# Paged attention on one core: four of the sixteen key pages of each half move from SyncE's queue to GpSimd's

## Chip, cores and metric

One core of a Trainium2 chip runs the whole program. The metric is the device time of one execution in microseconds (us), the median of several runs. The engines are TensorE (PE), VectorE (DVE), ScalarE (ACT), GpSimd (POOL) and SyncE (SP); SyncE only issues transfers here.

## What is computed

The program is a chain of a paged attention, a second small attention, a long convolution and a feed-forward layer, over 32 sequences of 32 tokens. The change lies in the paged attention, which is, cut to what matters:

```python
B, S, D, HQ, HK = 32, 32, 128, 32, 8
PAGES, PSIZE, NPP = 64, 32, 16
kc = k_cache[block_table].reshape(bsz, L, HK, D)        # 16 pages of 32 keys: L = 512
vc = v_cache[block_table].reshape(bsz, L, HK, D)
k_all = jnp.concatenate([kc, k], axis=1)                # and the 32 own keys
v_all = jnp.concatenate([vc, v], axis=1)
scores = jnp.einsum('bqhd,bkhd->bhqk', q, k_all) * SCALE
scores = jnp.where(valid[:, None, None, :], scores, -1e+30)
probs = jax.nn.softmax(scores, axis=-1)
o = jnp.einsum('bhqk,bkhd->bqhd', probs, v_all)
```

All of it is in 32-bit floats.

## The kernel before, in words

`project_all` makes queries, keys and values and stores them to DRAM (`q_dram`, `k_dram`, `v_dram`). `attend_pages` then runs over 32 batches. Each batch has two halves of four key heads, so there are 64 halves, numbered 0 to 63 here; each engine walks them in the same order, 16 heads to a loop iteration.

For each head, TensorE computes the scores of 4 x 32 query rows against 544 keys in two matrix products (L758 and L759), VectorE masks them and takes the row maximum (L911), ScalarE does the exponentials (L771), VectorE normalises (L887 to L891), TensorE transposes the probabilities (L825), ScalarE copies them back (L933), and TensorE multiplies them with the values (L839). The steps of several heads overlap: beside the scores of head j, TensorE does the transpose of head j - 2 and the product of head j - 3. The own keys' probabilities of a half are transposed together (L830) and multiplied with the own values in one product (L845), which closes the half.

The keys of a half lie in one of two slots of the tile `gathered_keys` (`m.kg`): sixteen pages of 64 KB and one block of own keys. Before the first scores of a half, `scores` (L748) waits for three counters: the queries (`q_in`), the pages (`k_in`) and the own keys (`own_k_in`).

Three queues fill the tiles:

- SyncE (`sync`, L780): for each half it reads the sixteen page places into registers (`page_places`, L246 and L248), waits until the scores of the half before the last are all done, which frees the slot (`scored`), adds one to a counter (`apart`, L125) and issues sixteen page loads (`load_pages`, L254). The pages of batch 0 are loaded earlier, during the projection.
- GpSimd (`gpsimd`, L797; `batch`, L802): for each half it waits for the same `scored`, issues the own keys (`load_own_keys`, L240) and one half of the queries of the next batch (`load_queries`, L235), then waits until the closing product L845 of the half before the last is done (`group_summed`), copies the row numbers (`gather_rows`, L260), issues four indirect gathers of value rows (`gather_block`, L275) and the own values (`load_own_values`, L281).
- On both engines the order is the order of the program.

Transfers issued by SyncE show in the trace under `hardware_dynamic`, those issued by GpSimd under `software_dynamic`.

Of the kernel before, what the change touches and what calls it, by code (L numbers as in the profile page):

```python
# [15 lines left out]
P = 128  # L16
B, S, DM = 32, 32, 512
# [4 lines left out]
HQ, HK, D = 32, 8, 128  # L22
REP = HQ // HK
PAGES, PSIZE, NPP = 64, 32, 16
L = NPP * PSIZE
LA = L + S
PAGE_BYTES = (HK // 2) * PSIZE * D * 4
# [94 lines left out]
def apart(eng, m):  # L122


    eng.sem_inc(m.passed, 1)  # L125


def build(nc, t):

    ctx = ExitStack()  # L130
    with ctx:
# [44 lines left out]
        projection = project_all(nc, t, m)  # L176
        m.big = sbuf("big", [P, HQ * TOK])
        attention = attend_pages(nc, t, m)
        with nc.Block() as block:
            @block.sync  # L180
# [52 lines left out]
def load_queries(sp, m, n, slot, half):  # L233
    cols = HQ * S // 2
    sp.dma_start(m.qb[:, (2 * slot + half) * cols:(2 * slot + half + 1) * cols],  # L235
                 m.q_dram[bass.ds(n, 1), :, half * cols:(half + 1) * cols].rearrange("o p n -> p (o n)")).then_inc(m.q_in[slot][half], 16)


def load_own_keys(sp, m, n, half):
    sp.dma_start(m.kg[:, half, NPP, :, :].rearrange("p h k -> p (h k)"),  # L240
                 m.k_dram[half, bass.ds(n, 1), :, :].rearrange("o p n -> p (o n)")).then_inc(m.own_k_in[half], 16)


def page_places(sp, m, regs, n, half):

    sp.reg_load(regs, m.places[half * S:half * S + 1, bass.ds(n * NPP, NPP)])  # L246
    first, last = half * PAGES * PAGE_BYTES, (half * PAGES + PAGES - 1) * PAGE_BYTES
    return [sp.snap(r, min_val=first, max_val=last) for r in regs]  # L248


def load_pages(sp, t, m, places, half):
    cache = t["kT"].rearrange("c a p n -> (c a p n)").bitcast(U8)
    for g, place in enumerate(places):
        sp.dma_start(m.kg[:, half, g, :, :].rearrange("p h k -> p (h k)").bitcast(U8),  # L254
                     cache[bass.ds(place, PAGE_BYTES)].rearrange("(p n) -> p n", p=P)).then_inc(m.k_in[half], 16)


def gather_rows(nc, pool, m, hb, n, half):
# [26 lines left out]
def gather_values(nc, pool, t, m, hb, n, half):  # L285
    gather_rows(nc, pool, m, hb, n, half)
    apart(pool, m)
    for k in range(KT):
        gather_block(pool, t, m, half, k)
    load_own_values(pool, m, n, half)  # L290


def project_all(nc, t, m):
# [75 lines left out]
    def sync(sp):  # L369
# [18 lines left out]
        for u in range(VU):  # L388
            if u == TILES:

                sp.wait_ge(x_low_ready, TILES)
                sp.wait_ge(places_ready, 2)
                load_pages(sp, t, m, page_places(sp, m, regs, 0, 0), 0)
            if u == TILES + 4:
                load_pages(sp, t, m, page_places(sp, m, regs, 0, 1), 1)
            if u % TILES == 1:
                c = u // TILES + 2
                sp.wait_ge(w_low_ready, KT * (c - 1))
                load_weights(c, c % 2)
            sp.wait_ge(released, u + 1 + LEAD)  # L400
            for b in range(BPT):
                sp.dma_start(m.v_dram[u // TILES, (u % TILES) * BPT + b, :, :, :].rearrange("h s d -> s h d"),
                             stage_v[b * S:(b + 1) * S, u % RING, :].rearrange("s (h d) -> s h d", h=HALF)).then_inc(v_out[u % RING], 16)
# [293 lines left out]
def attend_pages(nc, t, m):  # L697

    sem = m.sem
    kg, k_in, v_in, q_in = m.kg, m.k_in, m.v_in, m.q_in  # L700
# [29 lines left out]
    K_DMAS, V_DMAS = 16 * NPP, 16 * (KT + 1)  # L730

    FIRST = (NPP + 2) // 2

    def scores_bank(j):

        o = (j % 2) * 1024 + 512 - FIRST * PSIZE
        return m.psum[:, o:o + LA]
# [10 lines left out]
    def scores(pe, it, j, first):  # L748
        u, slot, h = PER * it + j, (j // HALF) % 2, j % HALF
        if j % HALF == 0:  # L750
            pe.wait_ge(q_in[(j // HK) % 2][slot], 16 * it + 16)
            pe.wait_ge(k_in[slot], (2 * it + j // HK) * K_DMAS + K_DMAS)
            pe.wait_ge(m.own_k_in[slot], (2 * it + j // HK) * 16 + 16)
        if not first:
            pe.wait_ge(maxed, u + 1 - 2 + LEAD)
        lhs = q_t[:, (j // HK) % 2, j % HK, :]
        first = FIRST * PSIZE
        nc.tensor.matmul(scores_bank(j)[:, 0:first], lhs, kg[:, slot, 0:FIRST, h, :], start=True, stop=True)  # L758
        nc.tensor.matmul(scores_bank(j)[:, first:LA], lhs, kg[:, slot, FIRST:NPP + 1, h, :], start=True, stop=True).then_inc(scored, 1)  # L759

    def first_scores(pe, j):
        if j == 0:
            for s in (scored, p_turned, summed, own_turned, group_summed):
                pe.sem_inc(s, LEAD)
        pe.wait_ge(m.released, m.released_all - 2 + 2 * j + LEAD)
        scores(pe, 0, j, True)
# [11 lines left out]
        exponentials(act, j, j)  # L778

    def sync(sp):  # L780
        regs = [sp.alloc_register(f"page{i}") for i in range(NPP)]

        def keys(n):

            for half in range(2):
                places = page_places(sp, m, regs, n, half)
                sp.wait_ge(scored, (2 * n + half) * HALF - HALF + LEAD)
                apart(sp, m)
                load_pages(sp, t, m, places, half)

        with sp.Fori(1, B) as n:
            keys(n)

        for i in range(2):
            sp.dma_start(m.wo_raw[:, i, :], t["wo"][i, :, :]).then_inc(m.wo_in[i], 16)

    def gpsimd(pool):  # L797
        gather_values(nc, pool, t, m, 1, 0, 1)
        for done in m.q_out:
            pool.wait_ge(done, m.q_out_all)  # L800

        def batch(n, next_slot):  # L802

            for half in range(2):
                pool.wait_ge(scored, (2 * n + half) * HALF - HALF + LEAD)
                load_own_keys(pool, m, n, half)
                if next_slot is not None:
                    load_queries(pool, m, n + 1, next_slot, half)
                pool.wait_ge(group_summed, 2 * n + half - 1 + LEAD)
                gather_values(nc, pool, t, m, 2 * n + half, n, half)  # L810

        batch(1, 0)
        with pool.Fori(1, ITERS - 1) as it:
            batch(2 * it, 1)
            batch(2 * it + 1, 0)
        batch(B - 2, 1)
        batch(B - 1, None)

    def tensor(pe):
# [28 lines left out]
        def iteration(it, first):  # L848
            for j in range(PER):
                if not (first and j < 2):  # L850
                    scores(pe, it, j, False)
                if first and j == 2:
                    pe.wait_ge(m.staged, m.staged_all - 3 + LEAD)
                if first and j == 3:
                    pe.wait_ge(m.staged, m.staged_all + LEAD)
                if not (first and j < 2):
                    turn(PER * it + j - 2, (j - 2) % PER)
                if j % HALF == 1 and not (first and j < 5):
                    turn_own(GPI * it + (j - 5) // HALF, (j - 5) // HALF % GPI)
                if not (first and j < 3):  # L860
                    output(it if j >= 3 else it - 1, PER * it + j - 3, (j - 3) % PER)
                if j % HALF == 2 and not (first and j < 6):
                    output_own(GPI * it + (j - 6) // HALF, (j - 6) // HALF % GPI)
# [98 lines left out]

    e = Plan()
    e.sync, e.gpsimd, e.scalar, e.vector, e.tensor = sync, gpsimd, scalar, vector, tensor
    e.first_scores, e.first_exponentials = first_scores, first_exponentials
    return e
# [1003 lines left out]
```

## Time and profile before

| What | Value |
|---|---|
| Median of 3 runs | 1426.99 us (1426.96 to 1427.58) |
| Profiled execution, its own time | 1432.45 us |
| Span of the profiled execution | 1430.7 us |
| TensorE, matrix products, busy | 1364.0 us, 95% |
| VectorE busy | 952.5 us, 67% |
| ScalarE busy | 823.8 us, 58% |
| GpSimd busy | 757.3 us, 53% |
| TensorE's granted clock, mean over the span | 0.99 of full |
| Transfers of SyncE's queue | 138.89 MB, 33.3% of the 16 DMA engines' span |
| Transfers of GpSimd's queue | 93.20 MB, 21.4% of the 16 DMA engines' span |

The attention stage runs from about 313 us to 983 us of the span. The profile describes one execution, slightly longer than the median; its span excludes what lies around the program's instructions. Busy time counts instructions that compute, and GpSimd's gathers; the register work of sequencers (marked q, as POOLq or SPq) is not in it. In the rows below, what stands in brackets is the idle time of the engine just before and what ended it; "issue" there means that nothing the profile shows ended it.

### The profile page before, as it was taken

The page shows a single profiled execution, that of the slowest core. Times are in us where ns is not written, and L with a number is a line of the kernel's source. Part 1 is how long each engine was busy: PE and PEld are TensorE (multiplying, and loading weights), DVE is VectorE, ACT ScalarE, POOL GpSimd, SP SyncE. Part 2 cuts the span into 40 slices and gives each one's busy share as a digit, 9 for nine tenths or more (in the row PEclk, how much of TensorE's full clock was granted, in tenths as well). Part 3 has the DMA queues.
Part 4 walks back from the last instruction along what each step waited for, and adds up shares of the span by engine and source line. Part 5 has one row for each costly group of instructions (what it writes and reads, how often), then busy time and mean ns, then how long its engine had stood idle before and what let it go on. Part 6 is the DMA issues. An engine that isn't in the chain of part 4 may idle for free. (4 is left out here: it accounts for less than half of the span.)

```text
span 1430.7 us, 30587 instructions
## 1 busy us (share of the span) xinstructions
PE 1364.0 (95%) x8343; PEld 1100.2 (77%) x8343; DVE 952.5 (67%) x2564; ACT 823.8 (58%) x2130; POOL 757.3 (53%) x970
## 2 busy tenths in 40 slices
PE   7999999999999999999999999998989998999998
PEld 5778888877888888888888888887868875565656
DVE  4687888876666776767667766766980007888627
ACT  4588989985555666656555655655422224555432
POOL 1187777795555655556555655553856641222021
PEclk9999999999999999999999999999999999999999
DMA  7543343357778787888788787874112150000372
GB/s 228 148 139 112 113 136 112 115 146 227 225 225 243 232 256 231 246 237 246 232 238 246 232 253 228 245 231 114 52 31 58 44 213 3 15 15 12 128 237 59
DMA packets 249435, 232.61 MB, mean 163 GB/s; under 512 B 30160, under 2 KB 210544, under 8 KB 247600
## 3 DMA queue, kind: packets, MB, share of 16 engines
q1 hardware_dynamic: 219088, 138.89, 33.3%
q0 software_dynamic: 30304, 93.20, 21.4%
q8 instruction: 21, 0.34, 0.1%
q14 instruction: 22, 0.18, 0.0%
HBM read 202.53 MB, written 29.44 MB: 162 GB/s over the span
## 5 line engine op out<-in xcount | busy, mean ns | idle before, releaser
L275 POOL DMA_INDIRECT gathered_values<-in_v,idx_now x256 | 261.1, 1020 | 113.9 <-issue 58.2
L911 DVE CUSTOM_DVE_ANT_0 wk<-psum,wk 128x544 f32<-128x544 f32 x256 | 185.6, 725 | 187.3 <-PE psum L759 179.7
L933 ACT ACTIVATE wk<-psum 128x512 f32<-128x512 f32 x256 | 152.9, 597 | 244.0 <-PE psum L825 244.0
L839 PE MATMUL psum<-wk,gathered_values 128*128 128x128 f32 x2048 | 271.9, 276 | 2.0 <-ACT wk L933 1.3
L839 PEld LDWEIGHTS psum<-wk,gathered_values 128*128 128x128 f32 x2048 | 249.6, 192 | 3.2 <-ACT wk L933 1.7
L442 POOL TENSOR_SCALAR roped<-raw,wk 128x128 f32<-128x128 f32 x320 | 195.3, 628 | 95.8 <-DVE raw L624 95.4
L771 ACT ACTIVATE wk<-wk,small 128x544 f32<-128x544 f32 x256 | 191.6, 748 | 26.8 <-DVE small L915 2.9
L758 PE MATMUL psum<-gathered_keys,qb 128*128 128x288 f32 x512 | 170.8, 415 | 16.5 <-DMA gathered_keys<-in_kT 8.7
L655 PE MATMUL psum<-w_high,x_high 128*128 128x512 f32 x384 | 158.3, 412 | 9.7 <-DVE w_low L565 9.7
L825 PE MATMUL psum<-ident,wk 128*128 128x128 f32 x1024 | 154.8, 274 | 0.4 <-DVE wk L891 0.3
L759 PE MATMUL psum<-gathered_keys,qb 128*128 128x256 f32 x512 | 152.7, 380 | 0.0
L657 PE MATMUL psum<-w_high,x_low 128*128 128x512 f32 x384 | 151.5, 395 | 0.0
L656 PE MATMUL psum<-w_low,x_high 128*128 128x512 f32 x384 | 151.5, 394 | 0.0
L825 PEld LDWEIGHTS psum<-ident,wk 128*128 128x128 f32 x1024 | 125.2, 141 | 30.8 <-DVE wk L891 6.3
L891 DVE TENSOR_SCALAR wk<-wk,small 128x512 f32<-128x512 f32 x256 | 126.9, 496 | 0.0
L758 PEld LDWEIGHTS psum<-gathered_keys,qb 128*128 128x128 f32 x512 | 82.3, 191 | 53.5 <-issue 52.7
L759 PEld LDWEIGHTS psum<-gathered_keys,qb 128*128 128x128 f32 x512 | 97.4, 190 | 26.9
L1051 POOL TENSOR_TENSOR out_low<-big,out_high 128x1024 fp32r<-128x1024 f32 x30 | 74.6, 2487 | 55.6 <-ACT out_high L1206 55.6
L260 POOL COPY idx_now<-idx 128x4 int32 (+1 forms) x64 | 11.9, 186 | 169.0 <-PE psum L845 169.0
L519 ACT ACTIVATE junk<-raw 128x128 f32<-128x128 f32 x320 | 95.2, 299 | 2.5
L655 PEld LDWEIGHTS psum<-w_high,x_high 128*128 128x128 f32 x384 | 72.9, 190 | 23.6 <-issue 6.8
L1073 PE MATMUL psum<-out_high,wo_high 128*128 128x512 f32 x256 | 80.6, 396 | 9.1 <-POOL wo_low L1055 5.2
(258 smaller groups left out, 2539.0 us busy)
## 6 DMA issues: line engine op xcount, KB each, us to landing
gathered_keys<-in_kT SPq DMA_DIRECT2D x1024, 64.0 KB
q_dram<-stage_q SPq DMA_DIRECT2D x64, 256.0 KB, 2.3
qb<-q_dram POOLq DMA_DIRECT2D x64, 256.0 KB
gathered_values<-in_w SPq DMA_DIRECT2D x11, 1024.0 KB, 5.4
wo_raw<-in_wo SPq DMA_DIRECT2D x32, 256.0 KB, 2.6
big<-lag_dram SPq DMA_DIRECT2D x32, 256.0 KB, 5.8
v_dram<-stage_v SPq DMA_DIRECT2D x64, 64.0 KB, 2.1
k_dram<-stage_q SPq DMA_DIRECT2D x16, 256.0 KB, 2.4
```

The source lines that it names most:

```text
L275: pool.indirect_dma_start(out=value_block(m, half, k), out_offset=None, in_=t["v"].rearrange("a g k n -> (a g k) n"), in_offset=bass.Indir ...
L442: ins = nc.gpsimd.tensor_scalar(roped[:, g, h * P:(h + 1) * P], raw[:, g, h * P:(h + 1) * P], rinv[:, 4 * g + h:4 * g + h + 1], 1.0, ALU.m ...
L655: nc.tensor.matmul(out, exact(x_high[:, tile, xk]), exact(w_high[:, slot, wk_]), start=(k == 0), stop=False)
L656: nc.tensor.matmul(out, exact(x_high[:, tile, xk]), exact(w_low[:, slot, wk_]), start=False, stop=False)
L657: ins = nc.tensor.matmul(out, exact(x_low[:, tile, xk]), exact(w_high[:, slot, wk_]), start=False, stop=(k == KT - 1))
L758: nc.tensor.matmul(scores_bank(j)[:, 0:first], lhs, kg[:, slot, 0:FIRST, h, :], start=True, stop=True)
L759: nc.tensor.matmul(scores_bank(j)[:, first:LA], lhs, kg[:, slot, FIRST:NPP + 1, h, :], start=True, stop=True).then_inc(scored, 1)
L771: nc.scalar.activation(probs[:, j % 4, :], masked[:, j % 2, :], ACT.Exp, bias=bias[:, j % 4:j % 4 + 1], scale=SCALE, accum_out=row_sum[:, ...
L825: ins = nc.tensor.transpose(turned_bank()[:, k * P:(k + 1) * P], probs[:, j % 4, k * P:(k + 1) * P], m.ident)
L839: ins = nc.tensor.matmul(out_bank(j // HALF)[:, r * P:(r + 1) * P], value_block(m, slot, k)[:, r * D:(r + 1) * D], probs_t[:, j % 2, k * P ...
L911: nc.vector.tensor_tensor_reduce(out=masked[:, j % 2, :], in0=scores_bank(j), in1=mask[:, j // HK, :], scale=1.0, scalar=-3.0e38, op0=ALU. ...
L933: nc.scalar.activation(probs_t[:, j % 2, :], turned_bank(), ACT.Copy).then_inc(p_copied, 1)
```

## The change

SyncE issues the first twelve pages of each half, GpSimd the last four, just ahead of the own keys. GpSimd reads their four places into registers of its own after the loads of the half before. The four loads count on the own keys' semaphore, so that `scores` waits for 12 x 16 on the one and 5 x 16 on the other for each half after the first of each slot. The pages of batch 0 are loaded as before, all sixteen by SyncE. Sizes, addresses and destinations of the transfers stay.

```diff
-def page_places(sp, m, regs, n, half):
+def page_places(sp, m, regs, n, half, first=0):
-    sp.reg_load(regs, m.places[half * S:half * S + 1, bass.ds(n * NPP, NPP)])
+    sp.reg_load(regs, m.places[half * S:half * S + 1, bass.ds(n * NPP + first, len(regs))])
...
-def load_pages(sp, t, m, places, half):
+def load_pages(sp, t, m, places, half, first=0):
     cache = t["kT"].rearrange("c a p n -> (c a p n)").bitcast(U8)
-    for g, place in enumerate(places):
+    for g, place in enumerate(places, first):
         sp.dma_start(m.kg[:, half, g, :, :].rearrange("p h k -> p (h k)").bitcast(U8),
-                     cache[bass.ds(place, PAGE_BYTES)].rearrange("(p n) -> p n", p=P)).then_inc(m.k_in[half], 16)
+                     cache[bass.ds(place, PAGE_BYTES)].rearrange("(p n) -> p n", p=P)).then_inc((m.own_k_in if first else m.k_in)[half], 16)
...
+    BY_POOL = 4
...
-            pe.wait_ge(k_in[slot], (2 * it + j // HK) * K_DMAS + K_DMAS)
-            pe.wait_ge(m.own_k_in[slot], (2 * it + j // HK) * 16 + 16)
+            pe.wait_ge(k_in[slot], (2 * it + j // HK) * (K_DMAS - 16 * BY_POOL) + K_DMAS)
+            pe.wait_ge(m.own_k_in[slot], (2 * it + j // HK) * 16 * (1 + BY_POOL) + 16)
...
     def sync(sp):
-        regs = [sp.alloc_register(f"page{i}") for i in range(NPP)]
+        regs = [sp.alloc_register(f"page{i}") for i in range(NPP - BY_POOL)]
...
+        regs = [pool.alloc_register(f"late_page{i}") for i in range(BY_POOL)]
+
         def batch(n, next_slot):

             for half in range(2):
+                places = page_places(pool, m, regs, n, half, NPP - BY_POOL)
                 pool.wait_ge(scored, (2 * n + half) * HALF - HALF + LEAD)
+                apart(pool, m)
+                load_pages(pool, t, m, places, half, NPP - BY_POOL)
                 load_own_keys(pool, m, n, half)
                 if next_slot is not None:
                     load_queries(pool, m, n + 1, next_slot, half)
```

In GpSimd's loop of `batch`, one half stood like this before, from the own keys (`k_dram` holds them) to the own values (`v_dram`):

```order
L240 DMA gathered_keys<-k_dram 128x128
L235 ISA
L235 DMA qb<-q_dram 128x512
L809 REGISTER_ALU
L260 ISA
L260 COPY idx_now<-idx 128x4
L261 REGISTER_ALU
L275 DMA gathered_values<-in_v,idx_now 128x512 x4
L281 DMA gathered_values<-v_dram 128x128
```

In the changed kernel the same loop has, between the own values of one half and the copy of the next (`in_kT` is the key cache):

```order
L281 DMA gathered_values<-v_dram 128x128
L246 ISA
L246 TENSOR_LOAD places
L248 ISA
L254 DMA gathered_keys<-in_kT 128x512 x4
L240 ISA
L240 DMA gathered_keys<-k_dram 128x128
L235 ISA
L235 DMA qb<-q_dram 128x512
L815 REGISTER_ALU
L260 ISA
L260 COPY idx_now<-idx 128x4
```

The register load and four page loads came in between the own values and the own keys; the gathers keep their place. In SyncE's loop of `keys` the first half of a batch shows the difference:

```order
 L246 TENSOR_LOAD places
 L248 ISA x2
-L787 REGISTER_ALU
-L254 DMA gathered_keys<-in_kT 128x512 x16
+L254 DMA gathered_keys<-in_kT 128x512 x12
```

Twelve page loads are left of sixteen, and nothing else moved on that queue.

## Rows read from the trace of the kernel before

**Rows 1.** Page, part 1: busy us (share of the span) xinstructions of each engine.

```profile
PE 1364.0 (95%) x8343; PEld 1100.2 (77%) x8343; DVE 952.5 (67%) x2564; ACT 823.8 (58%) x2130; POOL 757.3 (53%) x970
```

**Rows 2.** Timeline, TensorE, at the first L758 of five halves: start us, us, instruction.

```profile
335.98 0.72 PE L758 MATMUL psum<-gathered_keys,qb 128*128 128x288 f32 x2 [0.79 <-issue]
...
693.55 0.65 PE L758 MATMUL psum<-gathered_keys,qb 128*128 128x288 f32 x2
...
704.56 0.75 PE L758 MATMUL psum<-gathered_keys,qb 128*128 128x288 f32 x2 [0.75 <-issue]
...
714.62 0.65 PE L758 MATMUL psum<-gathered_keys,qb 128*128 128x288 f32 x2
...
973.78 0.65 PE L758 MATMUL psum<-gathered_keys,qb 128*128 128x288 f32 x2
```

**Rows 3.** DMA view, 703.2 to 704.4 us, then 713.0 to 714.4 us: packets by queue.

```profile
q1 hardware_dynamic: 298, 0.14, 45.4%
q0 software_dynamic: 1, 0.00, 0.0%
...
q1 hardware_dynamic: 55, 0.02, 5.8%
```

**Rows 4.** SyncE's queue: issues (702 to 710.15 us), lines L246 and L248, waits (400 to 960 us).

```profile
702.63 7.46 SPq L254 DMA_DIRECT2D gathered_keys<-in_kT  x16
...
L246 SPq TENSOR_LOAD <-places x2: 968/973/978, 700.6 to 710.2; - x2
...
L248 SPq FUSED_REGOPS  x4: 161/174/186, 701.6 to 711.5; - x4
...
SPq L125 <- PE psum L759: 50.7, 53, 3.9
```

**Rows 5.** Timeline, GpSimd, 701 to 713 us: start us, us, instruction [idle before].

```profile
701.74 0.18 POOL L260 COPY idx_now<-idx 128x4 int32 x1 [2.32 <-PE psum L845]
702.74 1.01 POOL L275 DMA_INDIRECT gathered_values<-in_v,idx_now  x1 [0.82 <-POOL idx_now L260]
...
708.30 0.60 POOL L240 DMA_DIRECT2D gathered_keys<-k_dram  x1
708.86 0.58 POOL L235 DMA_DIRECT2D qb<-q_dram  x1
712.71 0.19 POOL L260 COPY idx_now<-idx 128x4 int32 x1 [3.27 <-PE psum L845]
```

**Rows 6.** Groups by line, GpSimd, 400 to 960 us; then L275 and L240 over the run (min/median/max ns).

```profile
L240 POOL DMA_DIRECT2D gathered_keys<-k_dram x54 | 34.3, 636 | 0.0
L260 POOL COPY idx_now<-idx 128x4 int32 (+1 forms) x53 | 9.8, 185 | 137.9 <-PE psum L845 137.9
...
L275 POOL DMA_INDIRECT gathered_values<-in_v,idx_now x256: 945/1008/1445, 301.1 to 976.6; - x128
...
L240 POOL DMA_DIRECT2D gathered_keys<-k_dram x64: 537/606/802, 286.6 to 968.3; - x64
```

**Rows 7.** Line L235, 704 to 708.5 us, operations of the GpSimd sequencer.

```profile
L235 POOLq MOVE qb<-q_dram x1: 29/29/29, 705.2 to 705.2; - x1
```

**Rows 8.** GpSimd and DMA view around an own-keys load that stands alone (software queue).

```profile
316.00 0.61 POOL L240 DMA_DIRECT2D gathered_keys<-k_dram  x1
...
q0 software_dynamic: 6, 0.01, 9.5%
...
q0 software_dynamic: 2, 0.00, 0.1%
```

**Rows 9.** DMA view, 708 to 713 us: share of the 16 engines by queue.

```profile
q0 software_dynamic: 327, 0.97, 52.6%
q1 hardware_dynamic: 1461, 0.67, 47.7%
```

**Rows 10.** DMA view, 400 to 960 us: packets, MB, share of the 16 engines.

```profile
q0 software_dynamic: 24890, 77.43, 44.9%
q1 hardware_dynamic: 123770, 56.38, 36.0%
```

## The prediction

> **What bounds the kernel now.** I read the page first, to find the bound engine, then a timeline of TensorE at the start of single halves, then the queues. The busy times make TensorE the bound engine overall [rows 1]; the change touches the attention stage alone, so the question is what TensorE waits for there. The order of work gives the beat: one half (four heads of one batch) begins with L758, and its first L758 is the one that waits for keys. There are 64 halves; the third (group 2) begins at 335.98 us and the last (group 63) at 973.78 [rows 2], 61 steps, so a step takes 637.8 / 61 = 10.46 us. Now look at three starts in a row there: 693.55, 704.56 with 0.75 us idle before it, 714.62 with none. The step without a wait is 10.06 us, the step with one 11.01. TensorE alone would thus need 61 x 10.06 = 613.7 us, and 637.8 - 613.7 = **24.1 us**, 0.40 a step, is what waits for keys cost. This is the most that the change can give back.
>
> Which load is the late one? In the last 1.2 us before the late start 298 packets are of the hardware queue, that is SyncE's pages, and one of the software queue [rows 3]; own keys and queries, which travel on that one, were in. Before the start that did not wait, the hardware queue had nearly fallen silent: 55 packets in 1.4 us. So SyncE's last pages end the wait. SyncE issues sixteen pages in 7.46 us, 0.47 us each, then reads the next places (0.97 us, and 2 x 0.17 us of register work), and only then waits for the scores that free the slot, 50.7 us in 53 halves, 0.96 us each [rows 4]. SyncE is not short of time as such; the slot comes free late and sixteen issues in a row end late.
>
> GpSimd's part of a half [rows 5]: the copy at 701.74, four gathers from 702.74, own values (L281), own keys (L240) at 708.30, queries (L235) until 709.44, then idle 3.27 us to the next copy at 712.71. One such chain is 709.44 - 701.74 = 7.70 us. Over 53 halves the idle time before the copy is 137.9 us, 2.60 us each [rows 6].
>
> **The change part by part.** (1) *SyncE loses four issues of sixteen.* 4 x 0.47 = 1.9 us earlier end of the pages, and a shorter register load, hidden before the wait. The late start was late by 0.75 us, so SyncE's pages no longer set it, even if the last page took 1 us longer from issue to landing than now. This term takes all 0.40 us of a step away: -24.1 us.
>
> (2) *GpSimd gains four page loads in each half of batches 1 to 31.* They have the shape of L240 (128 rows of 512 B at an address from a register), so I price them by it. Back to back, these loads begin 0.56 us apart (708.30, 708.86) [rows 5], so 4 x 0.57 = 2.3 us; by the mean duration of L240, 0.636 us, it is 2.5 us [rows 6]. The idle 2.60 us covers either as long as a step is 10.46 us. At a faster beat the cover goes: GpSimd's own work is 10.46 - 2.60 = 7.86 us, and with the pages 7.86 + 2.3 = **10.16 us**, with 2.5 us 10.40 us. So GpSimd becomes as long as TensorE's 10.06 us, with nothing spare for a slow gather; several slow ones are in that mean already.
>
> (3) *The register read on GpSimd* (L246, one L248) stands between L281 and the wait for scores. GpSimd's sequencer runs ahead: it did L235's register work at 705.2, while L235 itself began at 708.86 [rows 7]. It has 3 us in hand, and the read costs 0.97 us on SyncE [rows 4] plus 0.17. I take nothing; the bounds are nothing and 1.14 us a half (rival D). The wait for scores comes free a little after the copy, long before 708.3, so it holds nothing back.
>
> (4) *Own keys go out 2.3 us later*, at 710.6 instead of 708.30, because they stand behind the pages; the queries behind them are for the next batch and may be late. What does a load on this queue take to land? No row gives it, so I bound it from both sides. Alone: L240 was issued at 316.00, and its last data packets fall between 318.2 and 318.6: 2.6 us [rows 8]. Behind gathers: queries issued at 708.86 were through shortly before 713.0: 4.1 us [rows 3, 9]. Own keys would be in between 713.2 and 714.7. I take the middle, 713.95, since the backlog ahead of them is smaller than it was for the queries now: in 708 to 713 the two queues filled the engines (52.6% and 47.7%) [rows 9], and four of SyncE's pages will not be in that crowd. Without waits this half would start at 703.81 + 10.06 = 713.87. GpSimd's chain hangs on the own-probabilities product (L845) in the half before the previous start, so a delay is shared by two halves: 0.1 us late is 0.04 us a step, 10.10 us; the late end, 0.8 us, gives 10.06 + 0.42 = 10.48 us.
>
> (5) *The bytes* are the same, and they travel on the other queue. Over 560 us the software queue moved 77.43 MB for 44.9% of the engines and the hardware queue 56.38 MB for 36.0% [rows 10]: 3.25 against 3.58 us a MB. The moved 0.26 MB costs 0.85 instead of 0.94 us: nothing either way.
>
> What ends the wait after the change is then not SyncE but the tail of GpSimd's chain: (2) says 10.16 to 10.40 us a step, (4) 10.06 to 10.48. I take **10.25 us**: above the 10.16 because the two come together and a slow gather now passes straight on to the own keys (the slowest took 1.45 us against 1.01 [rows 6]). Sum: 61 x (10.25 - 10.46) = -12.8 us, and as the first two halves gain nothing, -12.5. The profiled execution took 1432.45 us for a span of 1430.7 and becomes 1420.0; the median of the runs, 5.5 us below it, becomes 1426.99 - 12.5 = **1414.5 us**. A measurement of this kernel tells about 0.2%, 2.9 us, from no change.
>
> The Trainium skill has a rule against this change, in "DMA: Bandwidth & Descriptors", section "Issuing engines are not separate DMA queues": loads started by different engines share the same 16 DMA engines, so that starting them on several saves the sequencer's issue time and nothing else. By it the sum could hold no more than the 1.9 us of issue in (1), which is enough here; taken strictly, where transfers bind, it gives rival C.
>
> **The rivals.** *B, everything comes back.* Own keys land after 2.6 us, GpSimd keeps up, and each step is 10.06 us: 1426.99 - 24.1 = 1402.9. For it: the lone load [rows 8]. Against: 10.16 us of GpSimd work does not fit into 10.06. Chance 0.18.
>
> *C, transfers bind.* The queues are one pool of engines that is full from 708 to 713 [rows 9]. If SyncE's pages were late because of that crowd, moving them within it changes who is last, and own keys arrive as late as the pages did: 10.48 us by (4), hence 1427 within 3. Against: the mean share of both queues is 81% [rows 10], and the engines nearly fell silent (5.8%) before the start at 714.62. Chance 0.15.
>
> *D, GpSimd's chain gets longer than a step is now.* The register read at the end of its gathers stops the run-ahead, so its 0.97 + 0.17 us and the 0.8 us that a first gather shows after a stop (0.82 idle [rows 5]) are spent in the open: 10.16 + 1.14 = 11.3 us with the read alone, 12.1 with both. It decides from 10.46 - 10.16 = 0.3 us a half on. 61 x (11.3 - 10.46) = +51 us, 1478; 61 x 1.66 = +101, 1528, with both. A mild form is a page at 0.802 us, the slowest L240 [rows 6]: 7.86 + 3.2 = 11.06, +37 us. Against: the run-ahead [rows 7], and L240 at 0.56 us apart. Chance 0.20.
>
> **How the numbers follow.** The forecast (steps of 10.12 to 10.40 us, 1406 to 1423) has 0.47. The range goes from B's 1402 to 1436, where a step of 10.61 us ends: the 10.48 of (4) and 0.13 more, for the 2.5 us of (2) in place of 2.3. Nearly all of D lies above it. Faster by over 0.2%: forecast 0.47 and B 0.18, 0.65; within: C, nearly all, 0.14; slower: D and the rest of C, 0.21.
>
> **What would show it.** In the changed profile: SyncE's pages x12 in some 5.6 us; GpSimd's chain from copy to queries about 10.0 us and the idle time before the copy (L260) down from 2.60 to a few tenths; before a late start packets of the software queue instead of the hardware queue; steps between first L758 of a half near 10.25 us. Idle time of 1 us or more between L281 and the first page on GpSimd would show D; steps of 10.46 us with software packets last, C. I am wrong if GpSimd idles for over 1 us a half and the step has not shrunk, for then neither (1) nor (2) was what held it.

## The result, and the profile after

| | Before | Changed |
|---|---|---|
| Median of 4 runs | 1427.17 us (1426.96 to 1427.58) | 1411.24 us (1409.65 to 1415.09) |
| Profiled execution, its own time | 1432.45 us | 1409.65 us |
| Span of the profiled execution | 1430.7 us | 1407.8 us |
| Ratio | | 0.9884, 95% interval 0.9868 to 0.9901 |

The changed kernel is 15.9 us faster by the medians, 1.2%. The two profiles show a larger gain, 22.9 us of span, because the profiled execution of the kernel before took 5.3 us more than its median and that of the changed kernel is the fastest of its four, 1.6 us below.

The page's span and part 1:

```profile
span 1407.8 us, 30712 instructions
...
PE 1356.7 (96%) x8343; PEld 1097.2 (78%) x8343; DVE 954.0 (68%) x2564; ACT 823.5 (58%) x2130; POOL 881.4 (63%) x1219
```

GpSimd's instructions rise by 249 and its busy time by 124 us [rows 1]: of its transfers the page counts the added page loads as well, as it did own keys before.

The timeline of TensorE at the first L759 of six halves (L759 is the former L758; columns are start us, us, instruction, and idle time before it):

```profile
311.38 0.65 PE L759 MATMUL psum<-gathered_keys,qb 128*128 128x288 f32 x2
...
332.45 0.41 PE L759 MATMUL psum<-gathered_keys,qb 128*128 128x288 f32 x1
...
686.94 0.41 PE L759 MATMUL psum<-gathered_keys,qb 128*128 128x288 f32 x1
...
696.93 0.41 PE L759 MATMUL psum<-gathered_keys,qb 128*128 128x288 f32 x1
...
707.15 0.51 PE L759 MATMUL psum<-gathered_keys,qb 128*128 128x288 f32 x1
...
950.91 0.51 PE L759 MATMUL psum<-gathered_keys,qb 128*128 128x288 f32 x1 [0.85 <-DMA gathered_keys<-k_dram]
```

These rows answer to [rows 2]. Group 2 begins at 332.45, group 63 at 950.91, 618.46 us for 61 steps: 10.14 us instead of 10.46. 61 x 0.32 = 19.3 us of the 22.9 are here. Another 1.3 us is in the first two halves: from group 0, at 311.38, to group 2 took 21.07 us; before, group 0 began at 313.60 and that stretch took 22.38 us:

```profile
313.60 0.72 PE L758 MATMUL psum<-gathered_keys,qb 128*128 128x288 f32 x2
```

The other 2.2 us lie ahead of the attention stage, where the change does nothing; GpSimd's scaling of the projections (L442) took 0.63 us each before and 0.58 to 0.61 us in every later profile, whatever was changed in the kernel. So that part is the scatter between executions.

Over groups 2 to 63, idle time of more than 0.15 us stood before 26 of the 62 starts in the kernel before, 16.1 us in sum; in the changed kernel before 7 of them, 2.7 us, of which 0.85 us is the start of the last half. What TensorE waited for at L758 over 400 to 940 us, before, and at L759, after (waited for: us in total, times, longest):

```profile
PE psum L758 <- DMA gathered_keys<-in_kT: 6.1, 10, 2.0
PE psum L758 <- issue: 5.8, 12, 0.7
...
PE psum L759 <- DMA gathered_keys<-k_dram: 1.2, 5, 0.3
```

SyncE's queue, page issues of one half and the wait for the scores (line, releaser: us in total, times, longest), which answer to [rows 4]:

```profile
695.93 5.67 SPq L254 DMA_DIRECT2D gathered_keys<-in_kT  x12
...
SPq L125 <- PE psum L760: 163.5, 54, 3.6
```

Twelve issues take 5.67 us instead of 7.46, and SyncE now waits 163.5 / 54 = 3.03 us a half for the slot instead of 0.96. It ran out of work, but that alone does not say that its issues had been too late; the experiments come to that.

GpSimd's chain of one half, then the end of the next one (the idle time before it stands in brackets), which answer to [rows 5]:

```profile
691.00 0.59 POOL L281 DMA_DIRECT2D gathered_values<-v_dram  x1
691.56 2.29 POOL L254 DMA_DIRECT2D gathered_keys<-in_kT  x4
693.84 0.54 POOL L240 DMA_DIRECT2D gathered_keys<-k_dram  x1
694.36 0.54 POOL L235 DMA_DIRECT2D qb<-q_dram  x1
695.02 0.18 POOL L260 COPY idx_now<-idx 128x4 int32 x1
696.02 1.00 POOL L275 DMA_INDIRECT gathered_values<-in_v,idx_now  x1 [0.81 <-POOL idx_now L260]
...
704.36 0.56 POOL L235 DMA_DIRECT2D qb<-q_dram  x1
705.01 0.18 POOL L260 COPY idx_now<-idx 128x4 int32 x1
```

Own values end at 691.59 and the pages start at 691.56, without a gap: four in 2.29 us, own keys at 693.84, queries until 694.90, and the next copy at 695.02. The engine idles 0.12 us. One loop is 705.01 - 695.02 = 9.99 us, 0.1 us of it idle. Over 54 halves, and for the register read:

```profile
L254 POOL DMA_DIRECT2D gathered_keys<-in_kT x215 | 122.0, 586 | 0.0
L240 POOL DMA_DIRECT2D gathered_keys<-k_dram x54 | 30.2, 559 | 0.0
L260 POOL COPY idx_now<-idx 128x4 int32 (+1 forms) x54 | 9.9, 184 | 12.6 <-PE psum L851 9.9
...
L246 POOLq TENSOR_LOAD <-places x62: 317/329/537, 323.5 to 940.5; - x62
```

The idle time before the copy is 12.6 us, 0.23 us a half instead of 2.60 [rows 6]. The register read takes 0.33 us on GpSimd's sequencer and hides behind the gathers.

What comes last now shows in the DMA view of 695.0 to 696.7 us, just before the start at 696.93 (a start without idle time before it; the times of landing over all halves come after the experiments):

```profile
q0 software_dynamic: 120, 0.32, 63.5%
```

No packet of SyncE's queue is left in it; before the late start of [rows 3] there was almost nothing else. The shares of the engines over 400 to 940 us, which answer to [rows 10]:

```profile
q0 software_dynamic: 31580, 90.76, 55.2%
q1 hardware_dynamic: 91845, 41.84, 27.5%
```

The software queue rose from 44.9% to 55.2%, the hardware queue fell from 36.0% to 27.5%: 3.28 and 3.55 us a MB, the prices of before.

### The profile page after: what moved, and what is told of

The parts are those of the page before. It is cut to its first block and busy times, and to the rows that moved or that the text cites. A ratio compares the mean times of both kernels' runs of the same rounds, so it can differ in the third digit from the quotient of the medians.

```text
span 1407.8 us, 30712 instructions
## 1 busy us (share of the span) xinstructions
PE 1356.7 (96%) x8343; PEld 1097.2 (78%) x8343; DVE 954.0 (68%) x2564; ACT 823.5 (58%) x2130; POOL 881.4 (63%) x1219
## 5 line engine op out<-in xcount | busy, mean ns | idle before, releaser
L275 POOL DMA_INDIRECT gathered_values<-in_v,idx_now x256 | 260.7, 1018 | 109.8 <-issue 56.4
L442 POOL TENSOR_SCALAR roped<-raw,wk 128x128 f32<-128x128 f32 x320 | 184.8, 594 | 104.1 <-DVE raw L624 103.7
L772 ACT ACTIVATE wk<-wk,small 128x544 f32<-128x544 f32 x256 | 191.7, 749 | 27.5 <-DVE small L921 4.4
L759 PE MATMUL psum<-gathered_keys,qb 128*128 128x288 f32 x512 | 169.2, 412 | 3.5 <-DMA gathered_keys<-k_dram 2.7
L254 POOL DMA_DIRECT2D gathered_keys<-in_kT x248 | 140.2, 586 | 0.9 <-issue 0.9
L759 PEld LDWEIGHTS psum<-gathered_keys,qb 128*128 128x128 f32 x512 | 82.4, 191 | 37.2 <-issue 36.8
```

The costliest lines, as they stand in the source:

```text
L275: pool.indirect_dma_start(out=value_block(m, half, k), out_offset=None, in_=t["v"].rearrange("a g k n -> (a g k) n"), in_offset=bass.Indir ...
L442: ins = nc.gpsimd.tensor_scalar(roped[:, g, h * P:(h + 1) * P], raw[:, g, h * P:(h + 1) * P], rinv[:, 4 * g + h:4 * g + h + 1], 1.0, ALU.m ...
L772: nc.scalar.activation(probs[:, j % 4, :], masked[:, j % 2, :], ACT.Exp, bias=bias[:, j % 4:j % 4 + 1], scale=SCALE, accum_out=row_sum[:, ...
```

## The experiments

"Step" is (start of group 63 - start of group 2) / 61, read from each profile as above. It comes from one execution, and the profiled one can lie some us off its median: 5.3 us above it in the kernel before, 3.2 above in e7, 2.9 below in e5; 3 us are 0.05 us a step. Ratios are to the kernel before, run on the same chip; its median there was 1429.9 us for the first four runs, 1427.5 for the next four and 1424.0 for the last three, so kernels of different groups are compared by ratio or by step. e1, e2, e5 and e6 leave work out.

| Run | Median us | Ratio (95% interval) | Step us |
|---|---|---|---|
| Changed kernel | 1411.24 | 0.9884 (0.9868 to 0.9901) | 10.14 |
| e1 twelve pages only | 1403.63 | 0.9824 (0.979 to 0.9858) | 10.04 |
| e2 sixteen issues, four small | 1411.39 | 0.9874 (0.9841 to 0.9907) | 10.16 |
| e3 three pages on GpSimd | 1412.74 | 0.9889 (0.9855 to 0.9922) | 10.15 |
| e4 six pages on GpSimd | 1461.55 | 1.0227 (1.0193 to 1.0261) | 10.97 |
| e5 small queries, before | 1418.8 | 0.9938 (0.9922 to 0.9955) | 10.23 |
| e6 small queries, changed | 1408.7 | 0.9871 (0.9854 to 0.9887) | 10.11 |
| e7 queries by SyncE, 16 pages | 1415.53 | 0.9908 (0.9892 to 0.9925) | 10.26 |
| e8 queries by SyncE, 14 pages | 1425.43 | 0.9983 (0.9971 to 0.9996) | 10.38 |
| e9 two pages on GpSimd | 1410.91 | 0.9905 (0.9883 to 0.9927) | 10.14 |
| e10 five pages on GpSimd | 1431.77 | 1.0054 (1.0036 to 1.0071) | 10.48 |
| e11 own keys ahead of pages | 1409.34 | 0.9894 (0.9872 to 0.9916) | 10.13 |

### e1: twelve pages, and nothing in place of the other four

```diff
-            pe.wait_ge(k_in[slot], (2 * it + j // HK) * K_DMAS + K_DMAS)
+            pe.wait_ge(k_in[slot], (2 * it + j // HK) * (K_DMAS - 64) + K_DMAS)
...
-        regs = [sp.alloc_register(f"page{i}") for i in range(NPP)]
+        regs = [sp.alloc_register(f"page{i}") for i in range(12)]
```

> The kernel before, but of batches 1 to 31 only the first twelve pages of each half are loaded (by SyncE); the last four places of each slot keep what batch 0 put there, and GpSimd gets nothing. It tells what the four page loads cost where they went. My theory (SyncE's issues were late, GpSimd's chain is now the limit): TensorE's own pace in every step, 10.00 to 10.06 us, 1402 to 1406 us, some 6 to 9 us below the changed kernel. Rival (GpSimd's added loads cost nothing, TensorE is already the limit in the changed kernel): same as the changed kernel within 3 us, 1409 to 1413.

The first L758 of groups 2 and 63 (TensorE's timeline of this run):

```profile
333.06 0.41 PE L758 MATMUL psum<-gathered_keys,qb 128*128 128x288 f32 x1
...
945.66 0.41 PE L758 MATMUL psum<-gathered_keys,qb 128*128 128x288 f32 x1
```

612.60 / 61 = 10.04 us. The four loads, where they went, cost the changed kernel 0.10 us a step, 6 us; the theory's band is met. TensorE's own pace is thus at or a little below the 10.06 us that I read from one step.

### e2: sixteen issues, the last four of 8 KB

```diff
-def load_pages(sp, t, m, places, half):
+def load_pages(sp, t, m, places, half, whole=NPP):
     cache = t["kT"].rearrange("c a p n -> (c a p n)").bitcast(U8)
     for g, place in enumerate(places):
-        sp.dma_start(m.kg[:, half, g, :, :].rearrange("p h k -> p (h k)").bitcast(U8),
-                     cache[bass.ds(place, PAGE_BYTES)].rearrange("(p n) -> p n", p=P)).then_inc(m.k_in[half], 16)
+        rows = P if g < whole else 16
+        sp.dma_start(m.kg[0:rows, half, g, :, :].rearrange("p h k -> p (h k)").bitcast(U8),
+                     cache[bass.ds(place, PAGE_BYTES * rows // P)].rearrange("(p n) -> p n", p=rows)).then_inc(m.k_in[half], 16)
...
-                load_pages(sp, t, m, places, half)
+                load_pages(sp, t, m, places, half, 12)
```

> The kernel before, SyncE still issues sixteen page loads for each half, but in batches 1 to 31 the last four carry 16 of the 128 rows (8 KB instead of 64 KB); the rest of those pages is left out. It keeps the issue time of SyncE and takes away the bytes. Theory 'issue time' (sixteen issues in a row end 1.9 us too late, and a page lands some 3.9 us after its issue): the step stays near 10.46 us, 1422 to 1427 us. Rival 'crowd' (the shared DMA engines are full, bytes set the end): the step falls as with twelve pages, 1402 to 1410 us. In between (1411 to 1421) both have a share: the latency of the last page shrinks by part of a microsecond.

```profile
333.76 0.41 PE L759 MATMUL psum<-gathered_keys,qb 128*128 128x288 f32 x1
...
953.76 0.41 PE L759 MATMUL psum<-gathered_keys,qb 128*128 128x288 f32 x1
```

Above are the same two starts in this run: 620.00 / 61 = 10.16 us. SyncE still issues sixteen loads and the ratio is the changed kernel's, at the lower end of the expectation's middle case: both theories have a share. With the four issues kept, 0.29 of the 0.41 us a step between the kernel before and e1 are gone. This does not split the 0.41 us into a part for bytes and a part for issues: the wait ends as soon as the pages are early enough, by either way, and a small last page may also land sooner (the two are not told apart here). What it shows is that sixteen issues in a row do not by themselves make the wait, which is how I put it in the prediction; the bytes behind the issues count too.

### e3, e9, e10, e4: three, two, five and six pages on GpSimd

```diff
-    BY_POOL = 4
+    BY_POOL = 3
```

and 2, 5 and 6 in the other three runs.

> The changed kernel with three pages on GpSimd and thirteen on SyncE. Theory (GpSimd's chain and the own keys behind it set the step, SyncE's pages have 1.2 us to spare): chain 9.89 - 0.57 = 9.3 us, SyncE's pages 0.47 us later and still not last; the step goes to TensorE's pace of 10.00 to 10.06 us, 1403 to 1408 us. Rival (crowd on the engines, or TensorE already the limit): 1410 to 1413 us. If SyncE's pages come last again: above 1413 us.

> The changed kernel with six pages on GpSimd and ten on SyncE. Theory (GpSimd has 0.28 us left a half): chain 9.89 + 2 x 0.57 = 11.0 us, which becomes the step: 61 x (11.0 - 10.14) = +53 us, some 1464 us, with no idle time on GpSimd before the copy. Rival (only the landing of the own keys counts, and a delay is shared by two halves): step 10.14 + 0.57 = 10.7, some 1446 us, with idle time left on GpSimd.

> The changed kernel with two pages on GpSimd, fourteen on SyncE; queries stay on GpSimd, last. It is also the counterpart of the run with two pages and the queries on SyncE (1425). Theory 'crowd with an order' (what counts are the bytes served before the last key has landed; here the queries stand behind the own keys again): own keys no later than with three pages, SyncE's pages about level with them: step 10.15 to 10.30 us, 1411 to 1419 us, well below that counterpart. Rival (two pages on GpSimd are themselves what made that run slow): 1422 to 1427 us.

> The changed kernel with five pages on GpSimd, eleven on SyncE. Theory: GpSimd's chain is 9.89 + 0.56 = 10.45 us, above TensorE's pace, and is the step: 61 x (10.45 - 10.14) = +19 us, some 1430 us, idle time before the copy near nothing. Rival (GpSimd's chain can hide, only landings count): own keys 0.56 us later shared by two halves, less what SyncE frees: 1411 to 1420 us.

Six pages, GpSimd's chain of one half and the idle time before the copy over 49 halves:

```profile
700.83 0.71 POOL L281 DMA_DIRECT2D gathered_values<-v_dram  x1
701.53 3.42 POOL L254 DMA_DIRECT2D gathered_keys<-in_kT  x6
704.94 0.53 POOL L240 DMA_DIRECT2D gathered_keys<-k_dram  x1
705.46 0.54 POOL L235 DMA_DIRECT2D qb<-q_dram  x1
706.00 0.20 POOL L260 COPY idx_now<-idx 128x4 int32 x1
```

```profile
L260 POOL COPY idx_now<-idx 128x4 int32 x49 | 10.3, 210 | 0.0
```

The engine has no idle time at all, and the step is 10.97 us; with five pages it is 10.48 us with 0.4 us of idle time in 52 halves. Each page costs some 0.57 us of GpSimd. The fifth adds 0.34 us to the step, its price less the 0.23 us of idle time that was left, and the sixth 0.49 us. That is the bound of my term (2), and both runs came out as its theory said.

Three pages brought nothing, against what I expected: 1412.7 us and 10.15 us a step, though GpSimd then idles 40.6 / 54 = 0.75 us a half. It is where the rival of that expectation stood. Two pages gave 10.14 us (groups 2 and 63), with 70.9 / 54 = 1.31 us of idle time:

```profile
332.76 0.48 PE L759 MATMUL psum<-gathered_keys,qb 128*128 128x288 f32 x1
...
951.40 0.51 PE L759 MATMUL psum<-gathered_keys,qb 128*128 128x288 f32 x1 [0.38 <-DMA gathered_keys<-k_dram]
```

So from two to four pages it makes no difference. With two, own keys go out 1.05 us earlier in GpSimd's chain than with four, and land no earlier. The own keys' issue, and the start of their half, in the run with two pages:

```profile
704.88 0.54 POOL L240 DMA_DIRECT2D gathered_keys<-k_dram  x1
```

```profile
709.20 0.75 PE L759 MATMUL psum<-gathered_keys,qb 128*128 128x288 f32 x2
```

From issue to start 4.32 us; in the changed kernel it was 696.93 - 693.84 = 3.09 us. Neither start shows idle time of 0.15 us or more, but the landings say the same: the last count of the own keys' semaphore came 4.10 us after the issue here and 2.86 us after it there. That the rest of the time is spent on the shared engines is the likely reading; no run takes it apart.

### e5 and e6: a quarter of the queries' bytes

```diff
-def load_queries(sp, m, n, slot, half):
+def load_queries(sp, m, n, slot, half, part=1):
     cols = HQ * S // 2
-    sp.dma_start(m.qb[:, (2 * slot + half) * cols:(2 * slot + half + 1) * cols],
-                 m.q_dram[bass.ds(n, 1), :, half * cols:(half + 1) * cols].rearrange("o p n -> p (o n)")).then_inc(m.q_in[slot][half], 16)
+    sp.dma_start(m.qb[:, (2 * slot + half) * cols:(2 * slot + half) * cols + cols // part],
+                 m.q_dram[bass.ds(n, 1), :, half * cols:half * cols + cols // part].rearrange("o p n -> p (o n)")).then_inc(m.q_in[slot][half], 16)
...
-                    load_queries(pool, m, n + 1, next_slot, half)
+                    load_queries(pool, m, n + 1, next_slot, half, 4)
```

> The kernel before (sixteen pages on SyncE, none on GpSimd), but from batch 2 on each load of queries brings 128 of its 512 columns (64 KB instead of 256 KB); the rest of the queries is left out. No issue moves. Theory 'crowd with an order' (SyncE's pages are late because the software queue's bytes, the queries last among them, are served beside them): 0.2 MB fewer at some 3.25 us a MB is 0.6 us less before the pages have landed, shared by two halves: step 10.46 - 0.3 = 10.16 us, 1408 to 1414 us. Rival (my first reading: the sixteen issues in a row end too late): no change, 1424 to 1430 us.

> The changed kernel with the same cut of the queries (128 of 512 columns from batch 2 on, the rest left out). Theory (pages and own keys now go out ahead of the queries on the same queue, so the queries' bytes no longer delay them, and GpSimd's chain is as long as before): at most 2 us below the changed kernel, 1408 to 1413 us. Rival (every byte on the shared engines counts, wherever it stands): as large a gain as the same cut brings to the kernel before, 1396 to 1403 us.

In the kernel before, the cut took 0.22 us off a step (0.6% of the time) without touching an issue: the queries, which nobody waits for in that half, had been delaying SyncE's pages. I had expected 0.3 us and 1408 to 1414 us; the 1418.8 us lie between this band and the rival's 1424 to 1430, so the queries delay the pages, but by less than I thought. In the changed kernel, where pages and own keys stand ahead of the queries on the same queue, it took 0.03 us, and the ratios overlap (0.9871 and 0.9884).

### e7 and e8: SyncE issues the queries, behind its pages

```diff
+                if keys and i in (6, 9):
+                    sp.wait_ge(q_out[0], stored(PAIR * ITERS))
+                    for half in range(2):
+                        load_queries(sp, m, i // 9, i // 9, half)
...
-        def keys(n):
+        def keys(n, next_slot, wait_stores=False):
...
                 load_pages(sp, t, m, places, half)
...
+                if next_slot is not None:
+                    if wait_stores and half == 0:
+                        for done in m.q_out:
+                            sp.wait_ge(done, m.q_out_all)
+                    load_queries(sp, m, n + 1, next_slot, half)
...
                 load_own_keys(pool, m, n, half)
-                if next_slot is not None:
-                    load_queries(pool, m, n + 1, next_slot, half)
```

The loop over batches is written out in pairs, since the queries' slot alternates, and SyncE issues the queries of batches 0 and 1 among its last stores of the projection. e7 has all sixteen pages on SyncE, e8 fourteen there and two on GpSimd.

> The kernel before, all sixteen pages still on SyncE, but SyncE issues the queries too, behind the pages of the half (those of batches 0 and 1 during the projection's last stores); GpSimd keeps own keys, gathers and own values. No byte and no page moves, the queries' bytes go from ahead of or beside the last pages to behind them. Theory 'crowd with an order': the pages land some 0.6 to 0.85 us earlier, step 10.03 to 10.16 us, 1403 to 1413 us, level with the changed kernel or below. Rival 'issue time': SyncE's page issues end as late as before, 1424 to 1430 us.

> Both moves: two of sixteen pages go out on GpSimd (fourteen on SyncE), and SyncE issues the queries behind its pages. GpSimd's chain is 7.79 + 2 x 0.56 - 0.57 = 8.3 us and has 1.7 us left; SyncE issues 14 pages in 6.6 us. Theory: neither queue's keys are late, the step is TensorE's own 10.00 to 10.04 us, as with the twelve pages alone: 1402 to 1406 us, faster than the changed kernel. Rival (TensorE's pace in the changed kernel is already the end, or the engines' bytes still bind): 1408 to 1413 us.

e7 gains 0.9% with every page still on SyncE and every byte still moved. The order alone, queries behind the pages instead of beside them, gives most of what the change gives in a step (10.26 against 10.14, from 10.46). Its theory's band for the time was missed by 2.5 us, and so was the one for the step (10.03 to 10.16). The excess lies in the first halves behind the projection: groups 2 and 3 took 24.88 us there, 22.83 us in the kernel before and 20.11 us in the changed kernel, with this start of group 3:

```profile
348.11 0.48 PE L756 MATMUL psum<-gathered_keys,qb 128*128 128x288 f32 x1 [2.93 <-issue]
```

From group 8 to group 63 a step is 10.16 us in e7, 10.12 in the changed kernel and 10.39 in the kernel before. The pages remained the last to come.

e8 is the largest miss of this study: 1402 to 1406 was expected, 1408 to 1413 by its rival, and 1425.4 measured. Groups 2 and 63:

```profile
333.16 0.41 PE L757 MATMUL psum<-gathered_keys,qb 128*128 128x288 f32 x1
...
966.39 0.51 PE L757 MATMUL psum<-gathered_keys,qb 128*128 128x288 f32 x1 [0.41 <-DMA gathered_keys<-k_dram]
```

SyncE's issues in one half of it, then what TensorE waited for over 400 to 940 us:

```profile
705.29 6.58 SPq L254 DMA_DIRECT2D gathered_keys<-in_kT  x14
712.06 0.33 SPq L235 DMA_DIRECT2D qb<-q_dram  x1
```

```profile
PE psum L757 <- DMA gathered_keys<-k_dram: 7.9, 18, 1.0
```

TensorE's wait there is put down to own keys. The queries go out at 712.06, right behind SyncE's fourteen pages, and so into the time in which GpSimd's queue still has its two pages and own keys to bring in. e9 has the same two pages with the queries behind the own keys again, and runs a step in 10.14 instead of 10.38 us. So two pages are no cost; the queries beside the last keys are. That it is the sharing of the engines, and not something else in the rewritten SyncE loop, is an inference from e5, e7 and e9 together; no run shows it alone.

### e11: own keys ahead of the pages

```diff
-                load_pages(pool, t, m, places, half, NPP - BY_POOL)
-                load_own_keys(pool, m, n, half)
+                load_own_keys(pool, m, n, half)
+                load_pages(pool, t, m, places, half, NPP - BY_POOL)
```

> The changed kernel with the own keys issued ahead of the four pages on GpSimd instead of behind them. Theory: the last of the five loads lands when it did, whichever it is: 1409 to 1413 us, no change. Rival (the own keys are a slower load than a page, being read back from what the kernel stored, and their late place is what is left of the wait): 1403 to 1408 us.

No change: 10.13 us a step, a ratio of 0.9894. It makes no difference which of the five loads is issued last.

### When the loads land

Each landing of a load raises a semaphore, and the traces hold the times of these counts (some 5% of them at most are missing in these runs, so the last recorded one stands for the landing). The table has means over groups 8 to 61, in us. "All pages" runs from SyncE's first page issue of a half to the last count of the pages' semaphore and is the sum of the two columns before it, but for rounding. The last column is the own keys' semaphore, on which GpSimd's pages count as well.

| Run | SyncE's first to last page issue | Last issue to landing | All pages | Own keys, issue to last count |
|---|---|---|---|---|
| Kernel before | 7.13 | 4.28 | 11.41 | 4.50 |
| Changed kernel | 5.23 | 4.48 | 9.71 | 2.95 |
| e1 twelve pages only | 5.18 | 4.50 | 9.68 | 4.18 |
| e2 sixteen issues, four small | 7.10 | 3.76 | 10.86 | 4.43 |
| e5 small queries, before | 7.10 | 3.95 | 11.05 | 4.50 |
| e7 queries by SyncE, 16 pages | 7.09 | 3.84 | 10.93 | 4.58 |
| e8 queries by SyncE, 14 pages | 6.15 | 4.40 | 10.55 | 4.48 |
| e9 two pages on GpSimd | 6.17 | 4.33 | 10.49 | 4.01 |

In the kernel before, SyncE's pages were in last in all 54 halves, 0.37 us ahead of the start on average, 1.2 us behind the own keys. In the changed kernel they are in 1.52 us ahead of it, and the loads of GpSimd are last in all 54, 0.38 us ahead. The pages of SyncE land 1.70 us earlier than before: 1.90 us less between the first and the last issue, and 0.20 us more from the last issue to its landing. So the change takes SyncE's pages off the path by its four issues. e2, e5 and e7 work on the other column: all sixteen issues stay, and the landing comes 0.33 to 0.52 us sooner behind them.

No version with all of its work was clearly faster than the changed kernel; two, three and four pages and e11 lie within their intervals of each other.

## Why the prediction came out as it did

**What bounds it.** The step of 10.46 us with 10.06 us of TensorE in it, hence some 24 us to win, held: e1 reached 10.04 us without one wait of over 0.15 us at the start of groups 2 to 63.

**(1) SyncE's pages are no longer last.** Right, and for the reason given: their landing comes 1.70 us sooner, from 1.90 us less of issue, where I had 4 x 0.47 = 1.9, and it takes 0.20 us longer behind the last issue, within the 1 us that I allowed. What I did not name is the other part of their way, the 4.28 us from the last issue to the landing. It depends on what else is on the engines: e2, e5 and e7 keep the issues and win 0.29, 0.22 and 0.20 us a step. Issuing less is one cure of the wait, and moving bytes that nobody waits for is another.

**(2) GpSimd's loop.** Four loads took 2.29 us, as priced. The sum 7.86 + 2.3 = 10.16 us was 0.25 us too long: a step of 10.14 us with 0.23 us of idle time in it is 9.91 us of GpSimd's chain. Own keys fell from 0.636 to 0.559 us each and queries from 0.587 to 0.575, which is 0.09 us of it; the rest is spread over the loop. Idle time fell to 0.23 us, as foretold, and e4 and e10 show the wall right behind. But this chain does not set the step at four pages: with three and two pages it has 0.75 and 1.31 us to spare, and the step stays. That the step came within 0.02 us of the 10.16 is luck.

**(3) The register read** costs nothing: 0.33 us instead of the 0.97 us I bounded it by, and hidden. Rival D fell with it, though e10 shows how near the end of GpSimd's idle time was: one more page, and the kernel is slower than before by 0.5%.

**(4) Own keys last.** Right: GpSimd's loads are last in all 54 halves. Their time from issue to start was 3.09 us in the half shown, in my range of 2.6 to 4.1 and below its middle, 3.35. But the picture of a delay that goes with the issue was wrong: it is 4.50 us to the landing in the kernel before, 2.95 with four pages ahead of the own keys and 4.01 with two, with no gain in time. As long as GpSimd idles, an earlier issue does not bring an earlier landing.

**(5) Bytes at equal price.** Held: 3.28 and 3.55 us a MB.

**The size.** The term that was mis-sized is the step, 10.25 us foretold and 10.14 measured, from (2) and (4): 61 x 0.11 = 6.7 us too little gain by the profile, 3.4 by the medians (-12.5 against -15.9). I had also given the first two halves no gain; it was 1.3 us.

**Rival B** had everything come back. 0.32 of the 0.40 us a step did. My argument against it, that 10.16 us of GpSimd work do not fit into 10.06, was wrong, since the work is 9.91 us. What keeps the last 0.10 us from coming back (10.14 against e1's 10.04) goes with the four loads, but no run shows how.

**Rival C** failed: the own keys' semaphore is complete 9.74 us after the start of the half before, where SyncE's pages took 10.06 us. The Trainium skill's rule, that starting transfers on several engines saves only the issue time (page "DMA: Bandwidth & Descriptors", section "Issuing engines are not separate DMA queues"), agrees with the traces as far as the change goes: 1.90 us of issue saved, and pages that land 1.70 us sooner. As a ground for no gain it does not serve here, because the issue time lay on the path. And issue time is not all that the choice and order of queues decide: e7 moves no page and gains 0.9%. The Trainium skill, on the same page in the section "Queues, rings and completion order", says that each engine takes turns between the queues it has work for, a packet at a time. In the trace the software queue moved 77.43 MB in 24,890 packets and the hardware queue 56.38 MB in 123,770 [rows 10], 3.1 KB against 0.46 KB each. If the packets of the trace are those of the rule, SyncE's pages would get the smaller part while both queues have work. No run here shows that, or takes it apart from the order of issue.

## What to carry to other kernels

When the last transfer before a wait is late, look at both parts of its way: the issues ahead of it on its queue, and the time from its issue to its landing. The first is cut by giving issues to a queue with time to spare, the second by putting bytes that nobody needs yet behind it. An experiment that keeps the issues and cuts the bytes (e2), and one that cuts an unneeded load (e5), show whether the second part can be won; when the landings are in the trace, they tell which of the two a change has moved. And before loading work onto an engine that idles, take its idle time at the new, shorter beat: here 2.60 us held four loads of 0.57 us and not a fifth.

## What was not expected of the hardware

- Own keys took 2.95 us from issue to landing with four pages ahead of them and 4.01 us with two (means over 54 halves), and were in at the same point of the step: a load issued earlier was not there earlier.
- Taking 0.2 MB of queries off the other queue (e5) brought SyncE's last page in 0.33 us sooner behind its issue, 3.95 instead of 4.28 us.
- Moving 0.26 MB of queries from the end of one queue to the end of the other, beside the last keys, cost 0.24 us a step (e8 against e9), three quarters of the 0.32 us that the change gains.
- The register read took 0.97 us for sixteen registers on SyncE, 0.75 us for twelve there, and 0.33 us for four on GpSimd.
